# A sixth split unit in the first cross layer of a CIN ranking tower, with its low part made by GpSimd

## The chip, the cores and the metric

The kernel runs on one core of a Trainium2 chip. The metric is device time in microseconds (us) of one execution, as the median of several.

## The reference, cut to what matters

```python
e = jnp.stack([tbl_f[ids[:, f]] for f in range(32)], axis=1)      # 512 x 32 x 16
x0 = h = e
for i in range(3):
    z = (x0[:, :, None, :] * h[:, None, :, :]).reshape(B, F * G, E)
    y = relu(einsum('oc,bce->boe', W[i], z) + b[i][None, :, None])  # 128 outputs
    x_keep, h = (y[:, :64], y[:, 64:]) if i < 2 else (y, y)
    xs.append(x_keep)
z = sum(concatenate(xs, axis=1), axis=2)
h = relu(concatenate([z, dense_ctx], axis=1) @ W_top1 + b_top1)
y = relu(h @ W_top2 + b_top2) @ W_top3
```

Everything is float32. Cross layer 0 pairs the 32 fields with themselves; cross layers 1 and 2 pair the 32 fields with the 64 rows h of the layer before, which makes 2048 products for each of 512 x 16 columns.

## The kernel before, in words

**Tiling.** The 512 samples are cut into 17 chunks: two of 16 samples (256 columns) and fifteen of 32 (512 columns). For a cross layer 1 or 2, the 2048 products of a column are 16 tiles of 128 rows; two tiles make a unit, so a layer is eight units, k = 0 to 7. `KINDS` (line 36) says how each unit is multiplied by its weights, and one string serves both layers:

- **P**, plain: VectorE writes the product to `z_plain` (`make_unit`, L451) and TensorE multiplies it in float32 (`plain_products`, L618). The chip's trace shows such a product as two instructions for each tile, four for a unit.
- **S**, split: VectorE writes the product to `z_whole`, ScalarE rounds it to fp32r in `z_high` (`make_high`, L710), GpSimd subtracts to get the rest in `z_low` (`make_lows`, L358), and TensorE does six fp32r products for a unit: high by high and high by low weights (`high_products`, L595 and L597), low by high weights (`low_products`, L608).
- **D**: as S, but the product is written to PSUM (`z_psum`), and VectorE itself makes the low part (`make_low`, L478).

In words below, H3 is the four high products of unit 3 and L3 its two low products. `cross` (L623) issues the units in order, each unit's low products three units later (`LOW_LAG`), and those still due at the end of the layer one behind the other.

**Order of the work.** Each engine has its own program, written out by hand; semaphores tie them. For a chunk c TensorE does cross layer 1, then layer 0 of chunk c+1 (L580, L586), then cross layer 2. ScalarE, behind the last low products of layer 1, evacuates y to `h1a` (`evacuate_h`, L707, two instructions), to `h1_flat` and `kept01` (`evacuate_kept`), turns h (`turn_h`, L790, four copies), and then rounds layer 2's split units in order. GpSimd does, for each chunk: the low parts of layer 1, one small low part of layer 0 (L348), four gathers of embedding rows for a chunk ahead (`gather`, L340, an indirect DMA issued by GpSimd), the low parts of layer 2, and four more gathers. The chunks 1, 14, 15 and 16 have fewer gathers, 15 and 16 none.

**What else the change touches.** `copy_bases` (L739) copies layer 0's operands of the next chunk to PSUM (L745, L747); `make_w_high` (L724) and VectorE's `make_w_low` (L506) split the weights of a layer once, at the start; `w_whole` is where whole weights wait for that. SyncE's queue issues all other DMAs in program order: the weights of layer 2 (L314, L315), then chunk 1's operands `xrep` (`load_xrep`, L289). Rings: three `z_whole` buffers, six `z_high`/`z_low`, four `z_plain`, one `z_psum`.

Of the kernel before, what the change touches and what calls it, by code (L numbers as in the profile page):

```python
# [34 lines left out]

KINDS = "PPDSSPSD"
SPLIT_UNITS = [k for k in range(UNITS) if KINDS[k] != "P"]
PLAIN_UNITS = [k for k in range(UNITS) if KINDS[k] == "P"]
SPLITS = len(SPLIT_UNITS)
PLAINS = len(PLAIN_UNITS)  # L40

# [18 lines left out]
def kind_of(layer, c, k, chunks):  # L60

    if layer == 2 and c == chunks - 1 and KINDS[k] == "D":
        return "S"
    return KINDS[k]


def cin_tower(nc, ids, table, w0a, w0b, w0_rest, w1, w2, biases, dense,
# [43 lines left out]

    plains_to = {(2, c): plain_no[2, c, PLAIN_UNITS[-1]] + 1 for c in range(chunks)}
    splits_to = {(i, c): split_no[i, c, SPLIT_UNITS[-1]] + 1 for i in (1, 2) for c in range(chunks)}

    with ExitStack() as ctx:  # L115
# [27 lines left out]
        w0b_sb = sb("w0b_sb", [P, PAIR_TILES, P])  # L143
        w_plain = [None] + [sb(f"w{i}_plain", [P, PLAINS, UNIT, P]) for i in (1, 2)]
        w_low = [None] + [sb(f"w{i}_low", [P, SPLITS, UNIT, P], F32R) for i in (1, 2)]
        w_high = [None] + [sb(f"w{i}_high", [P, SPLITS, UNIT, P], F32R) for i in (1, 2)]
        w_rest = sb("w_rest", [REST, P])
# [6 lines left out]
        top3_sb = sb("top3_sb", [P, tiles2])  # L154
        out_sb = sb("out_sb", [1, batch])

        dense_sb = sb("dense_sb", [REST, batch])
        top1d_sb = sb("top1d_sb", [REST, hidden1])
        dense_parts = sb("dense_parts", [REST, batch], F32R)
        top1d_parts = sb("top1d_parts", [REST, hidden1], F32R)  # L160
# [5 lines left out]

        staging = sb("w_staging", [P, 2, SPLITS, UNIT, P])
        w_whole = [None, staging[:, 0], staging[:, 1]]

# [82 lines left out]
        def _(sp):  # L252
# [5 lines left out]
            sp.dma_start(bias_sb[:], biases).then_inc(bias_loaded, 16)  # L258
            sp.dma_start(w_whole[1], w1[:, PLAINS:UNITS]).then_inc(w_loaded[1], 16)
            sp.dma_start(w_plain[1][:], w1[:, 0:PLAINS]).then_inc(w_loaded[1], 16)  # L260

# [45 lines left out]
            for c in range(chunks):  # L307
                if c >= 2:
                    store_x0(c)
                load_rot(c)  # L310
                if c == 0:
                    store_x0(1)
                elif c == 1:
                    sp.dma_start(w_whole[2], w2[:, PLAINS:UNITS]).then_inc(w_loaded[2], 16)  # L314
# [15 lines left out]
            sp.wait_ge(score_ready, 1)  # L330
            sp.dma_start(out, out_sb[:]).then_inc(out_stored, 16)
            sp.wait_ge(out_stored, 16)

        @block.gpsimd
        def _(pool):
# [16 lines left out]
            def make_lows(layer, c):  # L352
                n = cols[c]
                for k in SPLIT_UNITS:
                    if kind_of(layer, c, k, chunks) == "S":
                        no = split_no[layer, c, k]
                        pool.wait_ge(high_made, no + 1)
                        nc.gpsimd.tensor_tensor(out=z_low[:, no % SPLIT_RING, :, 0:n],  # L358
                                                in0=z_whole[:, whole_no[layer, c, k] % WHOLE_RING, :, 0:n],
                                                in1=z_high[:, no % SPLIT_RING, :, 0:n].bitcast(F32),  # L360
                                                op=ALU.subtract).then_inc(low_made_pool, 1)

            def make_dense_low():


                pool.wait_ge(dense_high, 2)
                pool.wait_ge(low_made_pool, max(whole_no[2, chunks - 2, k] + 1 for k in SPLIT_UNITS if KINDS[k] == "S"))
# [51 lines left out]
        def _(dve):  # L419
# [86 lines left out]
            def make_w_low(layer):  # L506
                for j in range(SPLITS):
                    dve.wait_ge(w_high_ready, 1 + (layer - 1) * SPLITS + j + 1)
                    nc.vector.tensor_tensor(out=w_low[layer][:, j, :, :],
# [35 lines left out]
            for c in range(chunks):  # L545
# [15 lines left out]
            dve.wait_ge(score_acc, 1)  # L561
            nc.vector.tensor_copy(out_sb[:], y[0][0:1, 0:batch]).then_inc(score_ready, 1)

        @block.tensor
        def _(pe):
# [57 lines left out]
            def cross(layer, c):  # L623
# [81 lines left out]
        def _(act):  # L705
# [158 lines left out]
def _laid_out(inputs):  # L864
# [26 lines left out]
    for i in (1, 2):  # L891
# [29 lines left out]
```

## Time and profile before

| | |
|---|---|
| median of 3 runs | 500.84 us (500.59 to 501.01) |
| profiled execution, its own time | 501.61 us |
| its span in the trace | 499.8 us |
| busy share of the span | TensorE 96%, VectorE 88%, ScalarE 77%, GpSimd 76% |
| chain that ended last | TensorE 85%, GpSimd 7%, DMA 3%, ScalarE 2% |

The busy shares add up instruction times of an engine over the whole span. The chain that ended last follows the last instruction back to what released it, step by step. The timeline of an engine lists its instructions by start, with the idle time before one and what ended it in square brackets.

### The profile page before, as it was taken

The page shows a single profiled execution, that of the slowest core. Times are in us where ns is not written, and L with a number is a line of the kernel's source. Part 1 is how long each engine was busy: PE and PEld are TensorE (multiplying, and loading weights), DVE is VectorE, ACT ScalarE, POOL GpSimd, SP SyncE. Part 2 cuts the span into 40 slices and gives each one's busy share as a digit, 9 for nine tenths or more (in the row PEclk, how much of TensorE's full clock was granted, in tenths as well). Part 3 has the DMA queues.
Part 4 walks back from the last instruction along what each step waited for, and adds up shares of the span by engine and source line. Part 5 has one row for each costly group of instructions (what it writes and reads, how often), then busy time and mean ns, then how long its engine had stood idle before and what let it go on. Part 6 is the DMA issues. An engine that isn't in the chain of part 4 may idle for free.

```text
span 499.8 us, 5385 instructions
## 1 busy us (share of the span) xinstructions
PE 481.5 (96%) x1669; PEld 306.5 (61%) x1669; DVE 438.3 (88%) x440; ACT 383.8 (77%) x549; POOL 381.6 (76%) x258
## 2 busy tenths in 40 slices
PE   5759999999999999999999999999999999999988
PEld 2448765666666665666566665656666666656762
DVE  2459899999999999999999999999999999999820
ACT  2459889888796969887896969788887969698632
POOL 6658697979879797979789797979798797648560
PEclk9997999999999999999999999999999999999998
DMA  4868591908365562909174663819082644702000
GB/s 143 224 172 233 128 232 44 245 20 210 79 178 118 149 149 80 218 14 267 19 195 102 169 129 120 178 42 251 16 232 57 191 106 141 155 1 84 1 0 0
DMA packets 25502, 63.59 MB, mean 127 GB/s; under 512 B 7105, under 2 KB 12641, under 8 KB 21634
## 3 DMA queue, kind: packets, MB, share of 16 engines
q1 hardware_dynamic: 21378, 62.20, 48.4%
q0 software_dynamic: 4096, 1.06, 1.8%
q8 instruction: 13, 0.21, 0.2%
q14 instruction: 15, 0.12, 0.1%
HBM read 61.66 MB, written 1.57 MB: 127 GB/s over the span
## 4 chain that ended last, share of the span: by engine, by line
PE 85%; POOL 7%; DMA 3%; ACT 2%; issue 1%; SPq 1%; POOLq 0%; DVE 0%; ACTq 0%
PE y L618 30%; PE y L608 14%; PE y L595 14%; PE y L597 14%; PE y L580 10%; POOL z_low L358 3%; POOL gathered L340 3%; DMA w_plain<-w 2%; PE h1a L695 1%; PE y L586 1%; SPq L304 1%; PE h1b L695 1%; DMA gathered<-table,idx 1%; POOLq L115 0%; ACT h1b L790 0%
## 5 line engine op out<-in xcount | busy, mean ns | idle before, releaser
L358 POOL TENSOR_TENSOR z_low<-z_whole,z_high 128x1024 fp32r<-128x1024 f32 (+1 forms) x104 | 233.5, 2280 | 57.0 <-ACT z_high L710 56.7
L618 PE MATMUL y<-z_plain,w_plain 128*128 128x512 f32 (+1 forms) x408 | 177.9, 572 | 1.8 <-ACT kept L707 1.6
L340 POOL DMA_INDIRECT gathered<-table,idx x128 | 121.5, 949 | 34.5 <-issue 32.7
L595 PE MATMUL y<-z_high,w_high 128*128 128x512 f32 (+1 forms) x340 | 141.7, 420 | 0.9 <-ACT z_high L710 0.9
L710 ACT ACTIVATE z_high<-z_whole 128x1024 fp32r<-128x1024 f32 (+1 forms) x104 | 103.0, 1007 | 37.6 <-DVE z_whole L451 35.8
L597 PE MATMUL y<-z_high,w_low 128*128 128x512 f32 (+1 forms) x340 | 128.3, 380 | 0.0
L618 PEld LDWEIGHTS y<-z_plain,w_plain 128*128 128x128 f32 x408 | 77.7, 192 | 69.4 <-issue 63.9
L608 PE MATMUL y<-z_low,w_high 128*128 128x512 f32 (+1 forms) x340 | 104.2, 418 | 1.5 <-POOL z_low L358 1.5
L608 PEld LDWEIGHTS y<-z_low,w_high 128*128 128x128 f32 x340 | 61.2, 188 | 28.2 <-issue 14.3
L595 PEld LDWEIGHTS y<-z_high,w_high 128*128 128x128 f32 x340 | 64.6, 190 | 21.2 <-ACT z_high L710 5.2
L478 DVE TENSOR_TENSOR z_low<-z_psum,z_high 128x1024 fp32r<-128x1024 f32 (+1 forms) x66 | 75.9, 1151 | 1.2 <-ACT z_high L710 1.2
L597 PEld LDWEIGHTS y<-z_high,w_low 128*128 128x128 f32 x340 | 64.5, 190 | 18.6 <-issue 7.2
L710 ACT ACTIVATE z_high<-z_psum 128x1024 fp32r<-128x1024 f32 (+1 forms) x66 | 64.2, 972 | 5.1 <-DVE z_psum L451 2.3
L580 PE MATMUL y<-z_plain,w_sb 128*128 128x512 f32 (+1 forms) x136 | 57.8, 567 | 1.4 <-DVE z_plain L439 1.4
L451 DVE TENSOR_TENSOR z_plain<-xrep,h1a 128x1024 f32<-128x1024 f32 (+1 forms) x34 | 37.8, 1154 | 17.8 <-ACT h1a L707 17.8
L707 ACT ACTIVATE h1a<-y,bias_sb 64x512 f32<-64x512 f32 (+1 forms) x34 | 21.3, 626 | 30.1 <-PE y L608 29.6
L451 DVE TENSOR_TENSOR z_whole<-xrep,h1b 128x1024 f32<-128x1024 f32 (+1 forms) x35 | 40.3, 1151 | 1.7 <-POOL z_low L358 1.7
L451 DVE TENSOR_TENSOR z_plain<-xrep,h0a 128x1024 f32<-128x1024 f32 (+1 forms) x34 | 38.9, 1148 | 2.5 <-DMA xrep<-x_rows 2.4
L580 PEld LDWEIGHTS y<-z_plain,w_sb 128*128 128x128 f32 x136 | 25.5, 189 | 25.3 <-issue 23.8
L790 ACT ACTIVATE h0b<-kept 32x512 f32<-32x512 f32 (+1 forms) x68 | 38.6, 568 | 1.7
L790 ACT ACTIVATE h1b<-h_flat 32x512 f32<-32x512 f32 (+1 forms) x68 | 38.5, 566 | 1.6
L451 DVE TENSOR_TENSOR z_whole<-xrep,h0b 128x1024 f32<-128x1024 f32 (+1 forms) x34 | 39.0, 1148 | 0.0
(88 smaller groups left out, 458.4 us busy)
## 6 DMA issues: line engine op xcount, KB each, us to landing
xrep<-x_rows SPq DMA_DIRECT2D x120, 256.0 KB, 7.7
rot<-x_rows SPq DMA_DIRECT2D x30, 512.0 KB, 5.7
rot<-x_rows SPq DMA_DIRECT2D x19, 256.0 KB, 2.9
gathered<-table,idx POOLq DMA_INDIRECT x128, 4.3
xrep<-x_rows SPq DMA_DIRECT2D x16, 128.0 KB, 5.5
rest_rot<-x_rows SPq DMA_DIRECT2D x15, 128.0 KB, 2.1
w_staging<-w SPq DMA_DIRECT2D x2, 640.0 KB, 5.0
xrep<-top SPq DMA_DIRECT2D x2, 512.0 KB, 4.2
```

The costliest lines, as they stand in the source:

```text
L340: nc.gpsimd.indirect_dma_start(out=gathered[:, u, q * EMB:(q + 1) * EMB], out_offset=None, in_=table, in_offset=bass.IndirectOffsetOnAxis( ...
L358: nc.gpsimd.tensor_tensor(out=z_low[:, no % SPLIT_RING, :, 0:n], in0=z_whole[:, whole_no[layer, c, k] % WHOLE_RING, :, 0:n], in1=z_high[:, ...
L451: return nc.vector.tensor_tensor(out=to, in0=rows_of(xrep[:, c % 2, :, :], at, UNIT, n).rearrange("p (t n) -> p t n", t=UNIT), in1=h[layer ...
L478: nc.vector.tensor_tensor(out=z_low[:, no % SPLIT_RING, :, 0:n], in0=z_psum[:, psum_no[layer, c, k] % PSUM_RING, :, 0:n], in1=z_high[:, no ...
L580: last = nc.tensor.matmul(acc[:, 0:n], w0_sb[:, UNIT * k + t, :], z_plain[:, no % PLAIN_RING, t, 0:n], start=k + t == 0, stop=False)
L595: nc.tensor.matmul(y_of(layer, c)[:, 0:n], w_high[layer][:, j, t, :], z_high[:, no % SPLIT_RING, t, 0:n], start=False, stop=False)
L597: nc.tensor.matmul(y_of(layer, c)[:, 0:n], w_low[layer][:, j, t, :], z_high[:, no % SPLIT_RING, t, 0:n], start=False, stop=False)
L608: last = nc.tensor.matmul(y_of(layer, c)[:, 0:cols[c]], w_high[layer][:, j, t, :], z_low[:, no % SPLIT_RING, t, 0:cols[c]], start=False, s ...
L618: last = nc.tensor.matmul(y_of(layer, c)[:, 0:cols[c]], w_plain[layer][:, j, t, :], z_plain[:, no % PLAIN_RING, t, 0:cols[c]], start=k + t ...
L707: return nc.scalar.activation(dst, src, ACT.Relu, bias=bias)
L710: return nc.scalar.activation(dst, src, ACT.Copy)
L790: nc.scalar.activation(h[layer][1][SPREAD * g:SPREAD * (g + 1), 0:n], flat[at:at + SPREAD, :], ACT.Copy).then_inc(h_ready[layer][1], 1)
```

## The change

`KINDS` becomes one string for each layer: layer 2 keeps `PPDSSPSD`, layer 1 gets `PDSSSPSD`. So layer 1 has units 0 and 5 plain, 1 and 7 of kind D, and 2, 3, 4 and 6 of kind S. The weights are laid out by layer to match; each layer has a staging tile of its own, and the score is written to row 0 of `dense_sb`.

```diff
-KINDS = "PPDSSPSD"
+KINDS = [None, "PDSSSPSD", "PPDSSPSD"]
...
-                    sp.dma_start(w_plain[2][:], w2[:, 0:PLAINS]).then_inc(w_loaded[2], 16)
+                    sp.dma_start(w_plain[2][:], w2[:, 0:PLAINS[2]]).then_inc(w_loaded[2], 16)
+                    sp.wait_ge(w_loaded[2], 32)
                 load_xrep(c)
...
             def make_lows(layer, c):
                 n = cols[c]
-                for k in SPLIT_UNITS:
+                for k in SPLIT_UNITS[layer]:
...
                         make_last_low(2, c - 1)
+                    if k == 1 and layer == 2 and c == 0:
+                        make_w_low(2)
...
-                else:
-                    make_w_low(2)
...
                 turn_h(0, c)
-                if 0 < c < chunks - 1:
-                    copy_bases(c + 1)
-                for j, k in enumerate(SPLIT_UNITS):
+                for j, k in enumerate(SPLIT_UNITS[1]):
                     make_high(1, c, k)
                     if j == 1 and c:
                         evacuate2(c - 1)
-                    if j == 2 and c == 0:
-                        copy_bases(1)
+                    if j == 2 and c + 1 < chunks:
+                        copy_bases(c + 1)
...
                 if c == 2:
                     make_dense_high()
-                if c == 0:
-                    make_w_high(2)
...
                 turn_h(1, c)
-                for j, k in enumerate(SPLIT_UNITS):
+                if c == 0:
+                    make_w_high(2)
+                for j, k in enumerate(SPLIT_UNITS[2]):
                     make_high(2, c, k)
```

GpSimd's program in the full chunks, from the gathers between layer 1 and layer 2 of one chunk to layer 1 of the next but one (`z_low` are low parts, `gathered` the gathers, `rest_parts` the small low part of layer 0):

```order
 L340 DMA gathered<-table,idx 128x16 x4
 L358 TENSOR_TENSOR z_low<-z_whole,z_high 128x1024 x3
 L340 DMA gathered<-table,idx 128x16 x4
-L358 TENSOR_TENSOR z_low<-z_whole,z_high 128x1024 x3
+L358 TENSOR_TENSOR z_low<-z_whole,z_high 128x1024 x4
 L348 TENSOR_TENSOR rest_parts<-rest_whole,rest_parts 32x512
 L340 DMA gathered<-table,idx 128x16 x4
 L358 TENSOR_TENSOR z_low<-z_whole,z_high 128x1024 x3
 L340 DMA gathered<-table,idx 128x16 x4
-L358 TENSOR_TENSOR z_low<-z_whole,z_high 128x1024 x3
+L358 TENSOR_TENSOR z_low<-z_whole,z_high 128x1024 x4
```

Layer 1's low parts are four where they were three; nothing else moves there.

ScalarE's program in layer 1 of chunk 2 (`h0b` is the turned h of layer 0, `h1a<-rest_rot` and `h1b<-rot` the two copies of operands, `kept` the evacuation of layer 2 of the chunk before):

```order
 L790 ACTIVATE h0b<-kept 32x512 x4
-L745 ACTIVATE h1a<-rest_rot 32x512
-L747 ACTIVATE h1b<-rot 128x512
 L710 ACTIVATE z_high<-z_psum 128x1024
 L710 ACTIVATE z_high<-z_whole 128x1024
 L707 ACTIVATE kept<-y,bias_sb 128x256
+L710 ACTIVATE z_high<-z_whole 128x1024
+L745 ACTIVATE h1a<-rest_rot 32x512
+L747 ACTIVATE h1b<-rot 128x512
 L710 ACTIVATE z_high<-z_whole 128x1024 x2
 L710 ACTIVATE z_high<-z_psum 128x1024
```

The copies stand behind the third rounding in place of ahead of the first, and there is one rounding more.

ScalarE's program between the layers of chunk 0 (`w_high` are the rounded weights of layer 2):

```order
 L707 ACTIVATE kept<-y,bias_sb 64x256
 L790 ACTIVATE h1b<-h_flat 32x256 x4
+L710 ACTIVATE w_high<-w_whole 128x256 x5
 L710 ACTIVATE z_high<-z_psum 128x2x256
 L710 ACTIVATE z_high<-z_whole 128x2x256 x2
```

The five roundings of weights come here from their place ahead of the evacuation of layer 1.

## Rows read from the trace of the kernel before

**Rows 1.** The profile page: busy time of each engine, and a group of instructions.

```profile
PE 481.5 (96%) x1669; PEld 306.5 (61%) x1669; DVE 438.3 (88%) x440; ACT 383.8 (77%) x549; POOL 381.6 (76%) x258
...
L608 PE MATMUL y<-z_low,w_high 128*128 128x512 f32 (+1 forms) x340 | 104.2, 418 | 1.5 <-POOL z_low L358 1.5
```

**Rows 2.** The chain that ended last, in order of time: start us, us, what.

```profile
54.03 3.44 PE y L580 x8
...
76.46 3.43 PE y L580 x8
...
269.45 1.36 PE y L608 x6
270.81 3.43 PE y L580 x8
...
409.67 3.43 PE y L580 x8
```

**Rows 3.** Timeline of GpSimd (POOL), chunks 9 and 10, then chunk 15: start us, us.

```profile
262.41 7.12 POOL L358 TENSOR_TENSOR z_low<-z_whole,z_high 128x1024 fp32r<-128x1024 f32 x3
...
278.15 7.12 POOL L358 TENSOR_TENSOR z_low<-z_whole,z_high 128x1024 fp32r<-128x1024 f32 x3 [2.52 <-ACT z_high L710]
285.42 0.95 POOL L340 DMA_INDIRECT gathered<-table,idx  x1
...
290.12 7.13 POOL L358 TENSOR_TENSOR z_low<-z_whole,z_high 128x1024 fp32r<-128x1024 f32 x3
...
428.22 7.11 POOL L358 TENSOR_TENSOR z_low<-z_whole,z_high 128x1024 fp32r<-128x1024 f32 x3 [4.07 <-ACT z_high L710]
```

**Rows 4.** Timeline of ScalarE (ACT) around the end of layer 1 of chunk 9.

```profile
270.84 1.33 ACT L707 ACTIVATE h1a<-y,bias_sb 64x512 f32<-64x512 f32 x2 [1.87 <-PE y L608]
...
277.01 2.03 ACT L710 ACTIVATE z_high<-z_whole 128x1024 fp32r<-128x1024 f32 x2
...
286.04 0.59 ACT L745 ACTIVATE h1a<-rest_rot 32x512 f32<-32x512 f32 x1
```

**Rows 5.** GpSimd's groups, shapes apart, 76 to 410 us: busy us, mean ns.

```profile
L358 POOL TENSOR_TENSOR z_low<-z_whole,z_high 128x1024 fp32r<-128x1024 f32 x72 | 171.0, 2410 | 30.7 <-ACT z_high L710 30.5
```

**Rows 6.** Timeline of GpSimd in chunks 0, 1 and 2.

```profile
25.66 3.77 POOL L358 TENSOR_TENSOR z_low<-z_whole,z_high 128x512 fp32r<-128x512 f32 x3
...
40.83 3.75 POOL L358 TENSOR_TENSOR z_low<-z_whole,z_high 128x512 fp32r<-128x512 f32 x3
...
49.46 3.78 POOL L358 TENSOR_TENSOR z_low<-z_whole,z_high 128x512 fp32r<-128x512 f32 x3
...
68.08 7.13 POOL L358 TENSOR_TENSOR z_low<-z_whole,z_high 128x1024 fp32r<-128x1024 f32 x3
```

**Rows 7.** Timeline of ScalarE in chunks 0, 1 and 2.

```profile
33.16 1.64 ACT L710 ACTIVATE w_high<-w_staging 128x256 fp32r<-128x256 f32 x5 [5.22 <-DMA w_plain<-w]
...
36.01 0.90 ACT L707 ACTIVATE h1a<-y,bias_sb 64x256 f32<-64x256 f32 x2
...
37.82 1.58 ACT L790 ACTIVATE h1b<-h_flat 32x256 f32<-32x256 f32 x4
...
76.50 1.33 ACT L707 ACTIVATE h1a<-y,bias_sb 64x512 f32<-64x512 f32 x2 [0.47 <-PE y L608]
```

**Rows 8.** Timeline of SyncE's queue (SPq) at the start.

```profile
23.16 5.23 SPq L304 DMA_DIRECT2D xrep<-x_rows  x8
33.70 0.34 SPq L266 DMA_DIRECT2D x_rows<-gathered  x1
```

**Rows 9.** Timeline of TensorE (PE) at the start.

```profile
17.44 1.97 PE L580 MATMUL y<-z_plain,w_sb 128*128 128x256 f32 x8 [1.42 <-DVE z_plain L439]
...
36.13 0.36 PE L586 MATMUL y<-rest_parts,w_rest_parts 96*128 96x256 f32 x1 [4.19 <-ACT rest_parts L710]
38.05 3.75 PE L618 MATMUL y<-z_plain,w_plain 128*128 128x256 f32 x8 [1.56 <-ACT kept L707]
```

**Rows 10.** Busy time by stretch; the third number from the end is the granted clock.

```profile
38.00:41.00 3.00, 2.95 (x7) 2.44 (x8) 2.99 (x6) 2.88 (x7) 2.37 (x4) 0.50 0.97 315
```

More of the change, by code:

```diff
@@ L32 @@
 UNITS0 = PAIR_TILES // UNIT
-KINDS = "PPDSSPSD"
[L37 to L40, printed above, removed]
+KINDS = [None, "PDSSSPSD", "PPDSSPSD"]
+SPLIT_UNITS = [kinds and [k for k in range(UNITS) if kinds[k] != "P"] for kinds in KINDS]
+PLAIN_UNITS = [kinds and [k for k in range(UNITS) if kinds[k] == "P"] for kinds in KINDS]
+SPLITS = [units and len(units) for units in SPLIT_UNITS]
+PLAINS = [units and len(units) for units in PLAIN_UNITS]
 PLAIN_RING = 4
@@ L60, in kind_of @@
 def kind_of(layer, c, k, chunks):
-    if layer == 2 and c == chunks - 1 and KINDS[k] == "D":
+    if layer == 2 and c == chunks - 1 and KINDS[layer][k] == "D":
         return "S"
-    return KINDS[k]
+    return KINDS[layer][k]
 def cin_tower(nc, ids, table, w0a, w0b, w0_rest, w1, w2, biases, dense,
@@ L109, in cin_tower @@
         number_cross(2, c)
-    plains_to = {(2, c): plain_no[2, c, PLAIN_UNITS[-1]] + 1 for c in range(chunks)}
-    splits_to = {(i, c): split_no[i, c, SPLIT_UNITS[-1]] + 1 for i in (1, 2) for c in range(chunks)}
+    plains_to = {(2, c): plain_no[2, c, PLAIN_UNITS[2][-1]] + 1 for c in range(chunks)}
+    splits_to = {(i, c): split_no[i, c, SPLIT_UNITS[i][-1]] + 1 for i in (1, 2) for c in range(chunks)}
     with ExitStack() as ctx:
@@ L143, in cin_tower @@
         w0b_sb = sb("w0b_sb", [P, PAIR_TILES, P])
-        w_plain = [None] + [sb(f"w{i}_plain", [P, PLAINS, UNIT, P]) for i in (1, 2)]
-        w_low = [None] + [sb(f"w{i}_low", [P, SPLITS, UNIT, P], F32R) for i in (1, 2)]
-        w_high = [None] + [sb(f"w{i}_high", [P, SPLITS, UNIT, P], F32R) for i in (1, 2)]
+        w_plain = [None] + [sb(f"w{i}_plain", [P, PLAINS[i], UNIT, P]) for i in (1, 2)]
+        w_low = [None] + [sb(f"w{i}_low", [P, SPLITS[i], UNIT, P], F32R) for i in (1, 2)]
+        w_high = [None] + [sb(f"w{i}_high", [P, SPLITS[i], UNIT, P], F32R) for i in (1, 2)]
         w_rest = sb("w_rest", [REST, P])
@@ L154, in cin_tower @@
         top3_sb = sb("top3_sb", [P, tiles2])
-        out_sb = sb("out_sb", [1, batch])
         dense_sb = sb("dense_sb", [REST, batch])
         top1d_sb = sb("top1d_sb", [REST, hidden1])
+        out_sb = dense_sb[0:1, :]
         dense_parts = sb("dense_parts", [REST, batch], F32R)
@@ L164, in cin_tower @@
         top1_low = sb("top1_low", [P, 2, hidden1], F32R)
-        staging = sb("w_staging", [P, 2, SPLITS, UNIT, P])
-        w_whole = [None, staging[:, 0], staging[:, 1]]
+        w_whole = [None] + [sb(f"w{i}_whole", [P, SPLITS[i], UNIT, P])[:] for i in (1, 2)]
         spare = xrep[:, chunks % 2, :, :].rearrange("p j n -> p (j n)")
@@ L258, in _ @@
             sp.dma_start(bias_sb[:], biases).then_inc(bias_loaded, 16)
-            sp.dma_start(w_whole[1], w1[:, PLAINS:UNITS]).then_inc(w_loaded[1], 16)
-            sp.dma_start(w_plain[1][:], w1[:, 0:PLAINS]).then_inc(w_loaded[1], 16)
+            sp.dma_start(w_whole[1], w1[:, PLAINS[1]:UNITS]).then_inc(w_loaded[1], 16)
+            sp.dma_start(w_plain[1][:], w1[:, 0:PLAINS[1]]).then_inc(w_loaded[1], 16)
             def store_x0(c):
@@ L313, in _ @@
                 elif c == 1:
-                    sp.dma_start(w_whole[2], w2[:, PLAINS:UNITS]).then_inc(w_loaded[2], 16)
-                    sp.dma_start(w_plain[2][:], w2[:, 0:PLAINS]).then_inc(w_loaded[2], 16)
+                    sp.dma_start(w_whole[2], w2[:, PLAINS[2]:UNITS]).then_inc(w_loaded[2], 16)
+                    sp.dma_start(w_plain[2][:], w2[:, 0:PLAINS[2]]).then_inc(w_loaded[2], 16)
+                    sp.wait_ge(w_loaded[2], 32)
                 load_xrep(c)
@@ L330, in _ @@
             sp.wait_ge(score_ready, 1)
-            sp.dma_start(out, out_sb[:]).then_inc(out_stored, 16)
+            sp.dma_start(out, out_sb).then_inc(out_stored, 16)
             sp.wait_ge(out_stored, 16)
@@ L366, in make_dense_low @@
                 pool.wait_ge(dense_high, 2)
-                pool.wait_ge(low_made_pool, max(whole_no[2, chunks - 2, k] + 1 for k in SPLIT_UNITS if KINDS[k] == "S"))
+                pool.wait_ge(low_made_pool, max(whole_no[2, chunks - 2, k] + 1 for k in SPLIT_UNITS[2] if KINDS[2][k] == "S"))
                 for parts, whole, g in ((dense_parts, dense_sb, 2), (top1d_parts, top1d_sb, 1)):
@@ L506, in make_w_low @@
             def make_w_low(layer):
-                for j in range(SPLITS):
-                    dve.wait_ge(w_high_ready, 1 + (layer - 1) * SPLITS + j + 1)
+                for j in range(SPLITS[layer]):
+                    dve.wait_ge(w_high_ready, 1 + sum(SPLITS[1:layer]) + j + 1)
                     nc.vector.tensor_tensor(out=w_low[layer][:, j, :, :],
@@ L561, in _ @@
             dve.wait_ge(score_acc, 1)
-            nc.vector.tensor_copy(out_sb[:], y[0][0:1, 0:batch]).then_inc(score_ready, 1)
+            nc.vector.tensor_copy(out_sb, y[0][0:1, 0:batch]).then_inc(score_ready, 1)
         @block.tensor
@@ L590, in high_products @@
                 no = split_no[layer, c, k]
-                j = SPLIT_UNITS.index(k)
+                j = SPLIT_UNITS[layer].index(k)
                 n = cols[c]
@@ L601, in low_products @@
                 no = split_no[layer, c, k]
-                j = SPLIT_UNITS.index(k)
+                j = SPLIT_UNITS[layer].index(k)
                 if kind_of(layer, c, k, chunks) == "S":
@@ L614, in plain_products @@
                 no = plain_no[layer, c, k]
-                j = PLAIN_UNITS.index(k)
+                j = PLAIN_UNITS[layer].index(k)
                 pe.wait_ge(plain_made, no + 1)
@@ L633, in cross @@
                 for k in range(UNITS):
-                    if KINDS[k] == "P":
+                    if KINDS[layer][k] == "P":
                         plain_products(layer, c, k)
@@ L675, in _ @@
             pe.wait_ge(w_loaded[1], 32)
-            pe.wait_ge(w_low_ready, 1 + SPLITS)
+            pe.wait_ge(w_low_ready, 1 + SPLITS[1])
             for c in range(chunks):
@@ L685, in _ @@
                     pe.wait_ge(w_loaded[2], 32)
-                    pe.wait_ge(w_low_ready, 1 + 2 * SPLITS)
+                    pe.wait_ge(w_low_ready, 1 + SPLITS[1] + SPLITS[2])
                 cross(2, c)
@@ L725, in make_w_high @@
                 act.wait_ge(w_loaded[layer], 32)
-                for j in range(SPLITS):
+                for j in range(SPLITS[layer]):
                     round_high(w_high[layer][:, j, :, :],
@@ L895, in _laid_out @@
         w = w.transpose(1, 4, 0, 3, 2).reshape(P, UNITS, UNIT, P)
-        a[f"w{i}"] = w[:, PLAIN_UNITS + SPLIT_UNITS]
+        a[f"w{i}"] = w[:, PLAIN_UNITS[i] + SPLIT_UNITS[i]]
     a["biases"] = np.stack([f[f"L0_rec_b{i}"] for i in range(3)], axis=1)
```

## The prediction

> **What bounds the kernel now.** I read the busy shares first [rows 1]: TensorE is busy 96% of the span, GpSimd 76%. That points to TensorE alone, but a share of busy time is a mean over stages, so I read next, in the chain that ended last [rows 2], how long a chunk takes: layer 0's first product behind layer 1 starts at 76.46 us in chunk 2 and at 409.67 us in chunk 14, so 12 chunks take 333.2 us, 27.77 us each. The chain lies on TensorE there.
>
> The third view, GpSimd's timeline [rows 3], shows that a second chain is as long. I call E the moment at which ScalarE starts to evacuate layer 1, 270.84 us in chunk 9 [rows 4], and follow what GpSimd needs until the next E:
>
> - E to GpSimd's first low part of layer 2: ScalarE evacuates, turns h and rounds two units; the first rounding of an S unit ends halfway through the pair that starts at 277.01 [rows 4]. GpSimd starts at 278.15, having sat idle for 2.52 us for just this rounding [rows 3]. That is 7.31 us.
> - Three low parts and four gathers: 278.15 to 290.12 [rows 3], 11.97 us, without a wait. (262.41 and 290.12 are the same place in two chunks, 27.71 us apart.) Layer 1's low parts start when the last gather is issued.
> - Three low parts of layer 1: 7.13 us, 2.38 us each [rows 3].
> - Last low part to E: TensorE must still do L6 and L7, and ScalarE is released. In chunk 2 TensorE really waits for GpSimd (the low parts end at 68.08 + 7.13 = 75.21, and E is 76.50 [rows 6, 7]), so this costs 1.29 us.
>
> Sum: 7.31 + 11.97 + 7.13 + 1.29 = 27.70 us, against the 27.77 us that a chunk takes. TensorE bounds, but GpSimd's loop lies within 0.07 us of it, which is why TensorE's whole wait for GpSimd is only 1.5 us in the page [rows 1]. GpSimd's idle 2.52 us is no reserve: it lies inside the loop, as a wait for work that cannot start before layer 1 has ended.
>
> **The change, part by part.** A measurement of this kernel can tell about 0.2%, 1.0 us, from no change.
>
> *Unit 2 of layer 1 on TensorE.* A plain unit is four instructions: eight of them take 3.43 us [rows 2], so 1.72 us. A split unit is six products, and six low products take 1.36 us [rows 2]. The gain is 0.36 us in a full chunk and half in the two short ones, 16 x 0.36 = 5.8 us if TensorE stays the bound.
>
> *The same unit on VectorE and ScalarE.* VectorE writes one product either way. ScalarE gets one rounding more, 1.02 us (half of the pair of 2.03 [rows 4]). It sits idle 1.87 us ahead of E [rows 4], and that covers it; without that cover it would be 1.02 us a chunk.
>
> *The same unit on GpSimd.* One low part more, 2.38 us, in the part of its program that has no idle time: gathers ahead of it, and L6 and L7 behind it. It delays E, and E delays layer 2's evacuation, roundings and low parts, the gathers and the next layer 1. The loop becomes 27.70 + 2.38 = 30.08 us. TensorE's own work falls to 27.77 - 0.36 = 27.41 us, so it now waits about 2.7 us a chunk, in one or two places of which L6 is the surest. The term: 12 x (30.08 - 27.77) = 27.7 us. From chunk 1 to chunk 2 GpSimd was the bound already [rows 6, 7], so there the whole 2.38 us is added.
>
> For the length of a low part I use the start-to-start spacing (7.13 / 3); the group of 72 gives a mean span of 2410 ns [rows 5]. The Trainium skill, page "Perfetto Trace Analysis", section "GPSIMD Engine Instruction", says that a GpSimd span in a hardware profile is to be taken as unreliable and that spacing is to be used. By spans the term would be 0.4 us larger, by spacing it is as above; the trace agrees, as consecutive starts lie closer than the spans add up to.
>
> *Chunks 14 to 16.* No gathers stand behind layer 2 here, and GpSimd's low parts of layer 1 wait for ScalarE: they start at 428.22 [rows 3], 18.55 us after the E of chunk 14 (409.67 [rows 2]). The first one now belongs to unit 2, one product of about 1.13 us earlier on VectorE: 17.4 us. With four low parts and 1.29 us the next E comes after 17.4 + 9.5 + 1.29 = 28.2 us, against 27.77. Twice 0.45 us: +0.9 us.
>
> *Copies of operands.* Moved behind the third rounding, they let the first low part of layer 1 be ready sooner, but it waits for the gathers anyway in the full chunks. They now stand ahead of the roundings of units 4, 6 and 7, and what hides that is GpSimd: it needs unit 4's rounding only after two low parts. If this cover failed it would cost the copies' own time, 2 x 0.59 = 1.2 us [rows 4]. Taken at 0.
>
> *Last weights, and the start.* Before, ScalarE waits 5.22 us for the weights of layer 2 ahead of layer 1's evacuation, then rounds them in 1.64 us [rows 7]. Now evacuation comes first. My walk: the four low parts of chunk 0 start at 25.66, 1.26 us each [rows 6], end at 30.7, and E follows 0.8 us later (as 49.46 + 3.78 to 54.03 [rows 6, 2]): 31.5. Evacuation and turning take 3.4 us (36.01 to 39.40 [rows 7]), the weights 1.64 us, then about 2.5 us of half-size steps to the first low part of layer 2: 39.1 us in place of 40.83. The three low parts with their wait (4.4 us) and the gathers (4.9 us, 40.83 + 3.75 to 49.46) bring the low parts of chunk 1 to 48.4 in place of 49.46, and the fourth adds 1.26 us there: 0.2 us later, which I take as 0. Bounds: all 5.22 us of waiting gained and two half-size low parts lost, -2.7 us; nothing gained, +2.5 us.
>
> *SyncE's added wait* puts `xrep` of chunk 1 and chunk 2's stores behind the landing of the weights, at worst from 23.16 to 33.2 us, and the store from 33.70 to about 38.4 us [rows 7, 8]. GpSimd reaches layer 1 of chunk 1 only at 48.4, which hides it; uncovered it would be up to 4.7 us once.
>
> *The rest* (score in row 0 of `dense_sb`, staging tiles, index tables, one rounded weight unit more in ScalarE's early idle time) is on no path: 0.
>
> **Sum:** 27.7 + 2.4 + 0.9 + 0 = +31.0 us. The profiled execution takes 501.61 us, 0.77 us above the median, so it would be 532.6 us, and the median 500.84 + 31.0 = **531.8 us**.
>
> **The rivals.**
>
> *TensorE stays the bound (faster).* If a low part more fitted into GpSimd's 2.52 us of idle time [rows 3], every chunk would fall to 27.41 us: 500.84 - 5.8 = 495.0 us. For it: 2.38 is less than 2.52, and GpSimd is idle a quarter of the span [rows 1]. Against it: that idle time ends with a rounding that hangs on the end of layer 1. It decides where the added low part may end more than 2 us later without TensorE waiting for it; L6 allows 0.1 us. [...] Chance 0.06.
>
> *TensorE's clock falls in the new waits (slower still).* After 1.42 us idle eight instructions of 256 columns took 1.97 us, so the clock held; after 4.19 and 1.56 us idle they took 3.75 us at a granted 0.50, the 1.2 GHz of its two levels [rows 9, 10]. The waits foreseen, up to 2.7 us, lie between. At half speed the four products of L6 and L7 take twice their 0.91 us: 12 x 0.91 = 10.9 us more, 542.7 us. Chance 0.10.
>
> *The loop gives back a part.* If GpSimd's or ScalarE's steps run shorter once VectorE and TensorE wait more, by 0.7 us a chunk, 9 us fall away: 523 us. No row shows such a gain: low parts take 2.37 to 2.38 us wherever they stand [rows 3, 6]. Chance 0.06.
>
> **How the numbers follow.** My forecast has 0.78. Its own bounds: the start -2.7 to +2.5, SyncE up to +4.7, the copies once +1.2: 529 to 540 us. Reaching towards the clock and the give-back, the range is 524 to 541 us. Slower by over 0.2% in all cases but the first rival and a sliver between: slower 0.92, same 0.02, faster 0.06.
>
> **What would show it.** Right: from chunk 2 to 14 a period of about 30.1 us; GpSimd's four low parts of layer 1 back to back, its 2.5 us idle still ahead of layer 2; TensorE waiting for `z_low` at the end of every layer 1; ScalarE's idle time ahead of E longer. Wrong: a period near 27.4 us, or layer 1's low parts starting later than the last gather, or a granted clock under 1 in the full chunks.

## The result, and the profile after

The changed kernel takes 532.22 us (median of 4 runs, 530.67 to 532.28), against 500.71 us for the kernel before in the same runs: a ratio of 1.0628, with an interval of 1.06 to 1.0657. The profiled execution takes 532.24 us, 30.63 us more than the profiled one of the kernel before, with a span of 530.4 us. Medians are of all executions of a kernel, while ratios leave out those in a slower state, of which only e8 has one (505.89 us).

The page of the changed kernel: busy times, the chain that ended last (by engine, then by line), and TensorE's low products with their wait.

```profile
PE 484.5 (91%) x1703; PEld 308.0 (58%) x1703; DVE 442.4 (83%) x441; ACT 401.1 (76%) x567; POOL 419.4 (79%) x275
...
POOL 54%; ACT 17%; issue 11%; PE 9%; DVE 6%; DMA 2%; SPq 1%; POOLq 0%; ACTq 0%
...
L608 PE MATMUL y<-z_low,w_high 128*128 128x512 f32 (+1 forms) x374 | 117.6, 418 | 14.6 <-POOL z_low L358 14.6
```

The chain has moved from TensorE to GpSimd, and the low products now wait 14.6 us where they waited 1.5 [rows 1]. By busy share GpSimd is still only the third, with 79% behind TensorE's 91% and VectorE's 83%.

The moments E, as the starts of layer 1's evacuation in ScalarE's timeline of the changed kernel (they answer to [rows 2, 4]; in brackets ScalarE's idle time ahead):

```profile
53.42 0.90 ACT L707 ACTIVATE h1a<-y,bias_sb 64x256 f32<-64x256 f32 x2 [0.66 <-PE y L608]
...
78.18 1.33 ACT L707 ACTIVATE h1a<-y,bias_sb 64x512 f32<-64x512 f32 x2 [2.02 <-PE y L608]
...
258.41 1.33 ACT L707 ACTIVATE h1a<-y,bias_sb 64x512 f32<-64x512 f32 x2 [3.07 <-PE y L608]
...
438.60 1.33 ACT L707 ACTIVATE h1a<-y,bias_sb 64x512 f32<-64x512 f32 x2 [3.05 <-PE y L608]
...
467.27 1.33 ACT L707 ACTIVATE h1a<-y,bias_sb 64x512 f32<-64x512 f32 x2 [2.65 <-PE y L608]
...
495.81 1.33 ACT L707 ACTIVATE h1a<-y,bias_sb 64x512 f32<-64x512 f32 x2 [3.35 <-PE y L608]
```

With the E of before at 54.07, 76.50, 409.71, 437.44 and 465.18 us, each stretch can be set against its term:

| stretch | before | after | more | predicted |
|---|---|---|---|---|
| start to E of chunk 1 | 54.07 | 53.42 | -0.65 | 0 |
| chunk 1 to 2 | 22.43 | 24.76 | +2.33 | +2.4 |
| chunk 2 to 14 | 333.21 | 360.42 | +27.21 | +27.7 |
| chunk 14 to 16 | 55.47 | 57.21 | +1.74 | +0.9 |
| chunk 16 to the end of the span | 34.62 | 34.59 | 0 | 0 |

A full chunk takes 360.42 / 12 = 30.03 us. The chain in one of them, chunk 8 to 9, from E to E (start us, us, what):

```profile
258.41 0.03 ACT h1a L707
...
264.59 1.07 ACT z_high L710
265.66 0.07 issue
265.73 7.13 POOL z_low L358 x3
...
272.99 0.95 POOL gathered L340
...
277.72 9.45 POOL z_low L358 x4
287.17 0.04 issue
287.21 1.23 PE y L608 x4
288.44 0.02 issue
288.46 0.03 ACT h1a L707
```

This is the loop of the prediction, closed: 7.32 us to the first low part of layer 2, 11.99 us of low parts and gathers, 9.45 us for four low parts and 1.29 us to E, 30.05 us. TensorE is on it for 1.23 us only. GpSimd's timeline has the two groups of low parts, with its idle time still ahead of layer 2 and none ahead of layer 1:

```profile
265.73 7.13 POOL L358 TENSOR_TENSOR z_low<-z_whole,z_high 128x1024 fp32r<-128x1024 f32 x3 [2.49 <-ACT z_high L710]
...
277.72 9.44 POOL L358 TENSOR_TENSOR z_low<-z_whole,z_high 128x1024 fp32r<-128x1024 f32 x4
```

### The profile page after: what moved, and what is told of

Same layout as the page of the kernel before. It is cut to its first block, busy times and chain, and to the rows that moved or that the text cites. A ratio compares the mean times of both kernels' runs of the same rounds, so it can differ in the third digit from the quotient of the medians.

```text
span 530.4 us, 5506 instructions
## 1 busy us (share of the span) xinstructions
PE 484.5 (91%) x1703; PEld 308.0 (58%) x1703; DVE 442.4 (83%) x441; ACT 401.1 (76%) x567; POOL 419.4 (79%) x275
## 3 DMA queue, kind: packets, MB, share of 16 engines
q0 software_dynamic: 4096, 1.06, 2.1%
HBM read 61.66 MB, written 1.57 MB: 119 GB/s over the span
## 4 chain that ended last, share of the span: by engine, by line
POOL 54%; ACT 17%; issue 11%; PE 9%; DVE 6%; DMA 2%; SPq 1%; POOLq 0%; ACTq 0%
POOL z_low L358 43%; POOL gathered L340 11%; ACT z_high L710 6%; ACT h1b L790 6%; PE y L608 5%; ACT h1a L707 2%; DVE z_whole L451 2%; ACT h_flat L707 2%; DVE z_psum L451 1%; DVE z_plain L451 1%; PE h1a L695 1%; DVE z_low L478 1%; PE y L618 1%; PE y L595 1%; DMA xrep<-x_rows 1%
## 5 line engine op out<-in xcount | busy, mean ns | idle before, releaser
L358 POOL TENSOR_TENSOR z_low<-z_whole,z_high 128x1024 fp32r<-128x1024 f32 (+1 forms) x121 | 270.8, 2272 | 56.2 <-ACT z_high L710 55.9
L595 PE MATMUL y<-z_high,w_high 128*128 128x512 f32 (+1 forms) x374 | 155.9, 420 | 16.4 <-ACT z_high L710 16.2
L618 PE MATMUL y<-z_plain,w_plain 128*128 128x512 f32 (+1 forms) x340 | 150.2, 573 | 5.3 <-DVE w_low L511 3.9
L710 ACT ACTIVATE z_high<-z_whole 128x1024 fp32r<-128x1024 f32 (+1 forms) x121 | 119.9, 1004 | 38.4 <-DVE z_whole L451 36.6
L597 PE MATMUL y<-z_high,w_low 128*128 128x512 f32 (+1 forms) x374 | 140.8, 380 | 0.0
L608 PE MATMUL y<-z_low,w_high 128*128 128x512 f32 (+1 forms) x374 | 117.6, 418 | 14.6 <-POOL z_low L358 14.6
L618 PEld LDWEIGHTS y<-z_plain,w_plain 128*128 128x128 f32 x340 | 64.8, 192 | 58.6 <-issue 53.2
L595 PEld LDWEIGHTS y<-z_high,w_high 128*128 128x128 f32 x374 | 70.4, 188 | 47.4 <-ACT z_high L710 28.4
L597 PEld LDWEIGHTS y<-z_high,w_low 128*128 128x128 f32 x374 | 70.4, 188 | 18.5 <-issue 6.9
L451 DVE TENSOR_TENSOR z_whole<-xrep,h0b 128x1024 f32<-128x1024 f32 (+1 forms) x34 | 39.1, 1151 | 13.6 <-POOL z_low L358 13.6
L707 ACT ACTIVATE kept<-y,bias_sb 128x512 f32<-128x512 f32 (+3 forms) x51 | 33.5, 656 | 6.9 <-PE y L608 6.0
```

What stands on the lines that cost most here:

```text
L451: return nc.vector.tensor_tensor(out=to, in0=rows_of(xrep[:, c % 2, :, :], at, UNIT, n).rearrange("p (t n) -> p t n", t=UNIT), in1=h[layer ...
L595: nc.tensor.matmul(y_of(layer, c)[:, 0:n], w_high[layer][:, j, t, :], z_high[:, no % SPLIT_RING, t, 0:n], start=False, stop=False)
L597: nc.tensor.matmul(y_of(layer, c)[:, 0:n], w_low[layer][:, j, t, :], z_high[:, no % SPLIT_RING, t, 0:n], start=False, stop=False)
L608: last = nc.tensor.matmul(y_of(layer, c)[:, 0:cols[c]], w_high[layer][:, j, t, :], z_low[:, no % SPLIT_RING, t, 0:cols[c]], start=False, s ...
L618: last = nc.tensor.matmul(y_of(layer, c)[:, 0:cols[c]], w_plain[layer][:, j, t, :], z_plain[:, no % PLAIN_RING, t, 0:cols[c]], start=k + t ...
L707: return nc.scalar.activation(dst, src, ACT.Relu, bias=bias)
```

## The experiments

Twelve kernels were run. "Period" is the mean distance of E from chunk 2 to 14: 27.77 us before, 30.03 us in the changed kernel.

### The sixth unit, away and alone

e1 is the changed kernel with layer 1's old kinds; e2 is the kernel before with the new kinds and the layout that they need, and nothing else moved.

```diff
-KINDS = [None, "PDSSSPSD", "PPDSSPSD"]
+KINDS = [None, "PPDSSPSD", "PPDSSPSD"]
```

> All of the change but the sixth unit: layer 1 keeps PPDSSPSD. Theory (the added low part lengthens GpSimd's loop): the period of a full chunk is back at 27.8 us and only the start remains, E of chunk 1 about 2.5 us earlier than in the changed kernel (two half-size low parts less), 50.9 us; time 497.6 us. Rival (the moved copies or the weights cost the time): it stays near 530 us, with waits of TensorE for roundings.

Measured: 498.77 us, ratio 0.9949 (0.9932 to 0.9965). The period is 27.77 us; E of chunk 1 is at 51.24 us, 2.8 us earlier than before. The median is 2.2 us below that of the kernel before in the same runs, where 3.2 were expected. Behind the E of chunk 16 the profiled execution, 1.4 us above the median, takes 35.95 us for 34.62. That is TensorE's clock at the end of the program. The stretch between the same two steps of the chain there, in e1 and then in the kernel before (busy time of TensorE, its weight loads, VectorE, ScalarE, GpSimd; the third number from the end is the granted clock):

```profile
482.88:490.83 7.95, 7.95 (x17) 4.37 (x18) 0.00 (x0) 2.42 (x4) 0.00 (x0) 0.57 0.00 0
```

```profile
485.62:492.26 6.64, 6.47 (x17) 3.35 (x18) 0.00 (x0) 2.42 (x4) 0.00 (x0) 0.74 0.00 0
```

These 1.31 us are nearly all of the 1.33.

> Only the sixth unit; copies and weights where they were. Theory: full chunks keep the period of 30.03 us, since the gathers release GpSimd later than ScalarE does; the start loses its gain and one half-size low part, E of chunk 1 at 55.3 us (1.9 us later than in the changed kernel); in chunks 14 to 16 the copies ahead of the first rounding cost 0.6 us each. 534.6 us, some 2.4 us over the changed kernel. Rival (the moved copies carry part of the loss): under 530 us.

Measured: 534.14 us, ratio 1.0659 (1.0616 to 1.0701), with full chunks of 30.0 us, one chunk of 31.9 us (288.90 to 320.82; a copy of operands, in its old place, waits 2.79 us for a transfer there) and E of chunk 1 at 53.97 us, earlier than expected. So the sixth unit alone makes the loss, and the other edits together gain some 2 us, by e1's ratio 0.5%.

### One subtraction in two places of GpSimd's program

Both kernels are the kernel before plus one GpSimd subtraction of the size of a low part in 13 chunks, whose result nobody reads. In e7 it stands ahead of layer 1's low parts, in e6 ahead of layer 2's.

```diff
+                if 2 < c < chunks - 1:
+                    probe()
                 make_lows(1, c)
```

```diff
+                if 1 < c < chunks - 2:
+                    probe()
                 make_lows(2, c)
```

> The kernel before, with one GpSimd subtraction of the size of a low part (128x1024, on dead weight tiles, its result unused) ahead of layer 1's low parts in chunks 3 to 15; no unit is split anew and TensorE's, VectorE's and ScalarE's programs are those of before. Theory: the loop through GpSimd grows by 2.38 us less 0.07 in 12 chunks, period 30.0 us, 528 us. Rival (GpSimd's 2.5 us of idle time takes it): 501 us.

> The same subtraction, but ahead of layer 2's low parts in chunks 2 to 14, behind the gathers, where GpSimd sits idle for 2.52 us. Theory: it fits into the idle time, the period stays at 27.8 us (at most 0.1 us more), 500.7 to 502 us. Rival (any work added to GpSimd costs, whatever its place): 528 us.

GpSimd's timeline in e7, then in e6 (L348 is the added subtraction, L365 the low parts):

```profile
276.83 2.42 POOL L348 TENSOR_TENSOR w_staging<-w_staging,w_low 128x1024 f32<-128x1024 f32 x1
279.20 7.05 POOL L365 TENSOR_TENSOR z_low<-z_whole,z_high 128x1024 fp32r<-128x1024 f32 x3
```

```profile
272.52 2.39 POOL L348 TENSOR_TENSOR w_staging<-w_staging,w_low 128x1024 f32<-128x1024 f32 x1
275.07 7.11 POOL L365 TENSOR_TENSOR z_low<-z_whole,z_high 128x1024 fp32r<-128x1024 f32 x3 [0.15 <-ACT z_high L719]
```

e7 takes 528.69 us, ratio 1.0557 (1.0524 to 1.059), 28 us more than before; e6 takes 500.03 us, ratio 0.9999 (0.9973 to 1.0025), with a period of 27.77 us. The same 2.4 us cost 28 us in one place and nothing in the other, where they only shorten the wait for ScalarE from 2.52 us [rows 3] to 0.15. e7 changes no program but GpSimd's, and eight of its twelve chunks from 2 to 14 take 30.01 to 30.05 us: the place in GpSimd's loop is enough for the loss.

In the other four, 30.20 to 30.91 us long, TensorE's clock adds to it. TensorE's timeline at the end of layer 1 in two chunks, and the stretches behind the starts (columns as for e1 above):

```profile
195.38 1.20 PE L617 MATMUL y<-z_low,w_high 128*128 128x512 f32 x4 [1.59 <-POOL z_low L365]
...
225.41 2.07 PE L617 MATMUL y<-z_low,w_high 128*128 128x512 f32 x4 [1.58 <-POOL z_low L365]
```

```profile
195.50:198.50 3.00, 3.00 (x9) 1.69 (x10) 0.53 (x1) 1.86 (x3) 2.54 (x3) 1.00 0.03 4
225.50:228.50 3.00, 3.00 (x6) 2.06 (x7) 0.00 (x0) 0.96 (x2) 2.54 (x3) 0.50 0.02 2
```

Behind waits of the same length the granted clock stayed at 1.00 (2.4 GHz) in one chunk and fell to 0.50 (1.2 GHz) in the other, where the four products take 2.07 us for 1.20. In the profiled execution of e7, the slowest of its four with 532.85 us, this makes 2.2 us from chunk 2 to 14.

### Taking gathers out of the loop

In the changed kernel four gathers stand between layer 2 and layer 1 and four behind layer 1, where GpSimd waits anyway. e4 moves one from the first place to the second, e5 two, and e5 also has the copies of operands one rounding later.

```diff
-                    for q in range(lookups[c + 2] // 2, lookups[c + 2]):
+                    for q in range(3, lookups[c + 2]):
...
-                    for q in range(lookups[c + 3] // 2):
+                    for q in range(3):
```

> The changed kernel, but from chunk 1 on five of a chunk's eight gathers stand between the layers and three behind layer 2, in place of four and four. Theory: one gather of 1.25 us leaves the loop and fits into the idle time ahead of layer 2, so the period falls from 30.03 to 28.8 us (not below 28.65, where TensorE waits for unit 4's rounding, as in chunks 14 to 16); 516 us. Rival (GpSimd is busy in total, the place of its work is nothing): 532 us.

> The changed kernel with six gathers between the layers and two behind layer 2, and the copies of operands behind the fourth rounding in place of the third. Theory: GpSimd's loop and its whole work (30.03 less the idle 2.49) both come to about 27.55 us, TensorE's to 27.41 us; period 27.6 us, no long wait for unit 4's rounding; 499 to 502 us, so no faster than the run without the sixth unit (498.8). Rival (with the loop cut, the split unit's gain of 0.36 us a chunk shows): 496 us or less.

e4 takes 517.54 us, ratio 1.035 (1.0319 to 1.0381), period 28.80 us: 1.23 us less, a gather with its issue time. e5 takes 512.55 us, ratio 1.0239 (1.0213 to 1.0264), period 28.43 us: here the expectation missed, as the second gather brought 0.4 us where 1.25 us and a bound of TensorE were foreseen. What is late now is unit 4's product from VectorE: ScalarE waits for it, and TensorE for the rounding. ScalarE's and TensorE's timelines in e5:

```profile
267.60 1.06 ACT L710 ACTIVATE z_high<-z_whole 128x1024 fp32r<-128x1024 f32 x1 [0.81 <-DVE z_whole L451]
```

```profile
268.71 0.50 PE L595 MATMUL y<-z_high,w_high 128*128 128x512 f32 x1 [0.68 <-ACT z_high L710]
```

From its first product with layer 1's results on (249.18, E is at 247.82) VectorE runs without a pause over layer 2 and layer 1 up to that product; the rounding ends 20.8 us behind E, and TensorE's 7.5 us of high and low products follow it.

e11 tries to put that right with other units: e5's gathers, the copies in the changed kernel's place, and unit 4 plain with unit 5 split in its stead.

```diff
-KINDS = [None, "PDSSSPSD", "PPDSSPSD"]
+KINDS = [None, "PDSSPSSD", "PPDSSPSD"]
```

> The run with two gathers moved, but layer 1 is PDSSPSSD: the plain unit stands at 4 in place of 5, so units 5 and 6 are split and unit 4 gives TensorE 1.72 us of work ahead of the next rounding; copies of operands behind the third rounding again. Theory (a third chain: E, VectorE's products of layer 2 and layer 1 up to unit 4, ScalarE's rounding, TensorE's rest of layer 1; it made 28.41 us there): this order takes it away, the period falls to what GpSimd's work allows, 27.6 us, and the time to 499 to 501 us. Rival (TensorE's wait came from the rounding work in total): the period stays at 28.4 us, 512 us.

Measured: 509.77 us, ratio 1.0182 (1.0147 to 1.0217), period 28.30 us; missed too. GpSimd's timeline in e11 shows which chain is left:

```profile
264.23 9.49 POOL L358 TENSOR_TENSOR z_low<-z_whole,z_high 128x1024 fp32r<-128x1024 f32 x4 [0.69 <-ACT z_high L710]
```

With E at 246.72 this is 17.5 us from E to the rounding of unit 2, four low parts and 1.3 us: 28.3 us, the sum that the prediction had made for the chunks without gathers.

### The low part on VectorE

In e3 unit 4 of layer 1 is of kind D, so the added low part is VectorE's and GpSimd keeps three. e10 was meant to move the copies of operands as well, but its edit also put layer 2's evacuation of h behind the fourth rounding. e12 moves the copies alone.

```diff
-KINDS = [None, "PDSSSPSD", "PPDSSPSD"]
+KINDS = [None, "PDSSDPSD", "PPDSSPSD"]
...
-                    if j == 2 and c + 1 < chunks:
+                    if j == 3 and c + 1 < chunks:
                         copy_bases(c + 1)
...
-                    if j == 2 and c + 1 < chunks:
+                    if j == 3 and c + 1 < chunks:
                         evacuate_h(0, c + 1)
```

(The first hunk is e3, the first two are e12, all three e10.)

> The changed kernel, but layer 1 is PDSSDPSD: the sixth split unit is there, with its rounding on ScalarE and its products on TensorE, and one more low part is made by VectorE in place of GpSimd. Theory (the place of the low part is what costs): GpSimd is back at three, the period is 27.4 us (TensorE) to 27.8 us (VectorE, which had under 1 us idle and gets 1.13 us more); 492 to 499 us, I expect 497. Rival (the rounding or TensorE's waits for it cost): 520 us or more.

> The run with the sixth unit's low part on VectorE (PDSSDPSD), but the copies behind the fourth rounding. Theory: TensorE no longer waits for the copies ahead of unit 4's rounding (28.65 us a chunk there), and VectorE's own work, 28.2 us busy a chunk, is the bound: period 28.2 to 28.4 us, 506 to 509 us, still over the kernel before. Rival (VectorE's work is hidden): 27.4 to 27.8 us, 497 to 500 us.

> The kernel with the sixth unit's low part on VectorE, with the copies of operands, and they alone, behind the fourth rounding (the run e10 also moved layer 2's evacuation of h by mistake). Theory (its period of 28.65 us is the rounding of unit 4 behind the copies, and VectorE, busy 28.2 us in a chunk, comes next): period 28.2-28.4 us, 507-509 us, slower than before still. Rival (VectorE's work was only stretched by TensorE's waits): the period falls to 27.5 us, 497 us.

e3 takes 513.63 us, ratio 1.0255 (1.0223 to 1.0287), period 28.65 us: 19 us better than on GpSimd, and missed, as it is still slower than before. e10 takes 539.11 us, ratio 1.0782 (1.0729 to 1.0834), period 30.47 us, and says nothing on the copies: VectorE waits 1.34 us there for the evacuation moved by mistake (`h0a`), and e12, which differs from it in that edit alone, has a period of 28.60 us. e12 takes 510.49 us, ratio 1.0194 (1.0166 to 1.0222); its expectation missed in that the copies bring only 0.05 us a chunk. The window of a chunk in e12 (busy time of TensorE, its weight loads, VectorE, ScalarE, GpSimd, then the granted clock):

```profile
247.00:275.61 28.61, 27.75 (x96) 17.65 (x95) 28.25 (x27) 24.06 (x33) 23.12 (x16) 1.00 0.53 130
```

VectorE is busy 28.25 of 28.61 us. At most the 0.36 us that are left could be gained by better order, and the period lies 0.83 us above the 27.77 of the kernel before: with the low part on VectorE, VectorE's work stands in the way.

### The start, and the copies

e8 has the old kinds and the copies in their old place, so it keeps only the weights behind the evacuation and SyncE's wait.

```diff
                 turn_h(0, c)
+                if 0 < c < chunks - 1:
+                    copy_bases(c + 1)
...
```

> Only the weights behind the evacuation and SyncE's wait; the copies of operands back ahead of the first rounding, layer 1 PPDSSPSD. Theory: the copies' place is hidden here by ScalarE's idle time, so the time is that of the run without the sixth unit, 497.6 us, within 0.5 us. Rival (the copies decide when GpSimd starts): it is slower than that run by 0.5 to 1 us a chunk, 505 to 513 us.

Measured: 499.96 us, ratio 0.9957 (0.9926 to 0.9988), which can't be told from e1's 0.9949. In its profiled execution E of chunk 1 is at 51.24 us, as in e1, but E of chunk 2 at 78.81 us, 5.1 us later than in e1. ScalarE's timeline in chunk 2, in e8 and then in e1:

```profile
66.72 0.60 ACT L747 ACTIVATE h1b<-rot 128x512 f32<-128x512 f32 x1 [4.13 <-DMA rot<-x_rows]
```

```profile
67.45 0.60 ACT L747 ACTIVATE h1b<-rot 128x512 f32<-128x512 f32 x1 [0.80 <-DMA rot<-x_rows]
```

In e8 the copy waits 4.13 us for a transfer, with all of layer 1's roundings queued behind it; in e1 three roundings have gone ahead and 0.80 us are left. So in this execution e8 gives back the gain of the start, which e1 keeps by the copies' new place. A part of the 5.1 us can be TensorE's clock, which in e8 is 0.50 from about 68.5 to 72 us, behind a wait of 3.62 us; how much isn't shown. Seven of its eight other executions took 496.98 to 501.60 us, so the transfer need not be as late in them.

e9 is the changed kernel with the copies behind the fourth rounding.

```diff
-                    if j == 2 and c + 1 < chunks:
+                    if j == 3 and c + 1 < chunks:
                         copy_bases(c + 1)
```

> The changed kernel, with the copies of operands behind the fourth rounding of layer 1 (unit 4) in place of behind the third; nothing else. Theory (GpSimd's loop sets the full chunks; in chunks 14 to 16 it is unit 4's rounding behind the copies): the period from chunk 2 to 14 stays 30.0 us, chunks 14 to 16 fall from 28.6 to 28.2-28.4 us each, together 0.5-0.9 us less, and TensorE's waits for the rounding of unit 4 vanish; the median is about 531.5 us. Rival (the copies are part of what the full chunks pay): the period falls by up to 1.2 us, 518 us. Second rival (the copies now make layer 0 of the next chunk late): the period grows.

Measured: 531.99 us, ratio 1.062 (1.0581 to 1.0659). The period is 30.01 us, chunk 14 to 15 takes 28.42 us (28.67 in the changed kernel) and 15 to 16 28.55 us (28.54). The full chunks behave as the theory says. The end missed: chunks 14 to 16 lose 0.24 us in place of 0.5 to 0.9, and TensorE's wait in chunk 15 only falls from 0.94 to 0.68 us and doesn't vanish.

## Why the prediction was right, and where a step missed

**The term of the loop** was predicted at +27.7 and came out at +27.21 us. The period is 30.03 us for 30.08. The prediction's 7.13 / 3 = 2.38 us for a low part runs to the end of the third one and is not quite a spacing of starts. From the first start to that of the instruction behind them it is 2.35 us, before (262.41 to 269.47, three low parts) as after (277.72 to 287.13, four), and 27.70 + 2.35 gives 30.05.

e2 shows that the sixth unit makes the loss and e7 that the place in GpSimd's program is enough for it. e6 shows that the idle time ahead of layer 2 takes the same work only where that idle time stands; for layer 1 it was no reserve, as the changed kernel still has 2.49 us of it.

The Trainium skill, page "Perfetto Trace Analysis", section "Identifying the Most-Contended Engine", calls the engine with the highest occupancy the most contended one, and has TensorE's headroom judged not by its matmul share but by MFU (the share of its peak rate) and its weight loads, which are busy 58% here. The trace doesn't agree that the highest occupancy finds the bound: VectorE has 83% and 6% of the chain, GpSimd 79% and 54%.

**Chunk 1 to 2** was +2.33 for +2.4. **The start** was -0.65 for 0. ScalarE's timeline and then GpSimd's in the changed kernel (they answer to [rows 6, 7]):

```profile
31.31 0.90 ACT L707 ACTIVATE h1a<-y,bias_sb 64x256 f32<-64x256 f32 x2 [1.37 <-PE y L608]
...
34.74 1.64 ACT L710 ACTIVATE w_high<-w_whole 128x256 fp32r<-128x256 f32 x5
```

```profile
38.89 3.84 POOL L358 TENSOR_TENSOR z_low<-z_whole,z_high 128x512 fp32r<-128x512 f32 x3 [2.85 <-ACT z_high L710]
...
47.60 4.99 POOL L358 TENSOR_TENSOR z_low<-z_whole,z_high 128x512 fp32r<-128x512 f32 x4
```

Evacuation and low parts come within about 0.2 us of the walk (31.5 and 39.1), and the wait of 5.22 us for the weights [rows 7] is gone. But the three low parts go through in 3.84 us without the wait that the walk put at 4.4 us with them, so layer 1 of chunk 1 starts at 47.60 and not at 48.4 us.

**Chunks 14 to 16** are the step that missed: +1.74 for +0.9 us. The prediction let GpSimd decide there, and said of the copies that "what hides that is GpSimd: it needs unit 4's rounding only after two low parts". But TensorE needs that rounding too, for its high products. TensorE's timeline in the changed kernel, in a full chunk and then in chunks 15 and 16:

```profile
279.56 0.50 PE L595 MATMUL y<-z_high,w_high 128*128 128x512 f32 x1 [0.93 <-ACT z_high L710]
...
287.21 1.21 PE L608 MATMUL y<-z_low,w_high 128*128 128x512 f32 x4 [1.08 <-POOL z_low L358]
```

```profile
459.73 0.50 PE L595 MATMUL y<-z_high,w_high 128*128 128x512 f32 x1 [0.94 <-ACT z_high L710]
488.27 0.50 PE L595 MATMUL y<-z_high,w_high 128*128 128x512 f32 x1 [0.79 <-ACT z_high L710]
```

In a full chunk the first wait costs nothing, since the second, for GpSimd, ends later. In chunks 15 and 16 there is no second wait, and the first decides. GpSimd's part of the step holds: its four low parts end 26.99 and 27.06 us behind E (at 456.11 + 9.48 and 484.85 + 9.48 us in its timeline), where 26.9 was foreseen. ScalarE's timeline in chunks 15 and 16 shows what stands ahead of the rounding that TensorE waits for:

```profile
457.58 0.59 ACT L745 ACTIVATE h1a<-rest_rot 32x512 f32<-32x512 f32 x1
458.12 0.57 ACT L747 ACTIVATE h1b<-rot 128x512 f32<-128x512 f32 x1
458.64 1.04 ACT L710 ACTIVATE z_high<-z_whole 128x1024 fp32r<-128x1024 f32 x1
...
486.13 1.14 ACT L710 ACTIVATE top_high<-xrep 128x512 fp32r<-128x512 f32 x2
487.17 1.04 ACT L710 ACTIVATE z_high<-z_whole 128x1024 fp32r<-128x1024 f32 x1
```

In chunk 15 it is the copies, and e9 puts a size on them: 0.25 us of chunk 14 to 15, not the 1.2 us that the prediction named for a cover that fails. What is left, 28.42 us, is VectorE's chain to unit 4's product, the same that bounds e5. Chunk 16 has no copies; two roundings of the top layer's weights stand in their place, and e9, which doesn't move them, leaves that chunk as it was. No run moves these two.

The parts missed by -0.5 us (loop), -0.1 (chunk 1 to 2), -0.65 (start) and +0.8 (chunks 14 to 16). That the sum came out only 0.4 us off is in part luck, as they have different signs.

**The rivals.** The clock didn't fall in the full chunks of the changed kernel. From E of chunk 2 to E of chunk 14 the stretch has both waits in each chunk (columns as for e1 above):

```profile
78.18:438.60 360.42, 336.40 (x1141) 210.95 (x1140) 323.96 (x300) 288.17 (x385) 304.73 (x192) 1.00 0.51 124
```

But the rival was a real one: in e7 the clock did fall behind four of the waits, and a chunk became up to 0.9 us longer, about the 0.91 us that the prediction gave it. There TensorE waits for the most part in one place, up to 1.59 us, and in the changed kernel in two, 0.93 and 1.08 us; whether that made the difference no run tests. The faster case is refuted in its premise, and it also named too high a prize: in no run where the sixth unit was split did a chunk come below 28.3 us, because other chains, through VectorE, ScalarE and GpSimd's low parts, lie just above 27.77 us there (e3, e5, e11, e12). That TensorE's own work is 27.41 us a chunk was therefore never seen as a period.

The best version is e1, without the sixth unit: 498.77 us, below both kernels.

## What to carry to other kernels

Add up the loop from one release of a buffer or layer to the next for every engine, not the busy shares: an engine with a quarter of its time idle can lie within 0.07 us of the bound. Idle time is a reserve only for work that may stand in that very place of the engine's program, and a probe of the same length, put in two places, shows it at the price of two runs. Before moving work off the bound, look for the third and fourth chain too: here the variants met others at 28.3, 28.4 and 28.6 us, so that a gain of 0.36 us on 27.77 could not be had by any of the ways tried.

## What the runs showed of the hardware

A wait costs TensorE more than the idle time that its timeline shows. The changed kernel's timeline at the first wait:

```profile
278.00 0.39 PE L595 MATMUL y<-z_high,w_high 128*128 128x512 f32 x1
278.23 0.40 PE L597 MATMUL y<-z_high,w_low 128*128 128x512 f32 x1
279.56 0.50 PE L595 MATMUL y<-z_high,w_high 128*128 128x512 f32 x1 [0.93 <-ACT z_high L710]
279.89 0.40 PE L597 MATMUL y<-z_high,w_low 128*128 128x512 f32 x1
```

In a row, products start 0.23 us apart, but each is listed with 0.39 to 0.40 us, so they overlap. The last one ahead of a wait covers some 0.16 us in which the next would have started. Behind the wait, the second product starts 0.33 us after the first, 0.10 us later than in a row. So the 0.93 us of idle time are about 1.2 us lost, and the 1.08 us of the second wait, worked out in the same way, about 1.4. Together that is some 2.6 us, about what lies between this chunk's 30.05 us and the 27.41 us that the prediction put at TensorE's work.

The two waits, in every full chunk, left the granted clock at 1.00; behind waits of 1.57 to 1.59 us in e7 it fell to 0.50 in four chunks and stayed at 1.00 in others.
